# Output projection once per two pairs of heads, one copy for two query tiles, row sums from a ones column

**Profiler page.** How to read it: one execution, slowest core, us unless ns; L and a number is a source line. 1 busy time by engine, 2 the same in 40 slices (tenths; PEclk the granted TensorE clock), 3 DMA queues, 4 the chain that set the end, 5 groups by cost and what they waited for, 6 DMA issues and landing times. The chain is left out here.

```text
span 3837.8 us, 90136 instructions
## 1 busy us (share of the span) xinstructions
PE 3487.9 (91%) x29924; PEld 3139.4 (82%) x29924; DVE 3004.0 (78%) x4884; ACT 2364.0 (62%) x5622; POOL 820.8 (21%) x830
## 2 busy tenths in 40 slices
PE   0899996999999899989989998998999999599998
PEld 0799995888788788878878887887888888499998
DVE  7899984777877777777777777777777777599996
ACT  1454543776677677667767766776776777344544
POOL 2223221111122112112211211221121121123232
PEclk9999998999999999999999999999999999799999
DMA  6111114444535444443544444454444444211110
GB/s 211 64 53 55 55 36 125 107 102 106 131 95 119 104 116 114 110 116 96 119 103 116 114 109 116 99 121 98 116 114 103 111 110 110 91 41 51 57 49 34
DMA packets 162617, 374.13 MB, mean 97 GB/s; under 512 B 19696, under 2 KB 61552, under 8 KB 161776
## 3 DMA queue, kind: packets, MB, share of 16 engines
q1 hardware_dynamic: 162288, 370.30, 37.4%
HBM read 129.31 MB, written 39.58 MB: 44 GB/s over the span
## 5 line engine op out<-in xcount | busy, mean ns | idle before, releaser
L1234 ACT ACTIVATE at_eT_hi<-at_t_ps 128x512 f16<-128x512 f32 (+3 forms) x1536 | 744.1, 491 | 529.1 <-PE at_t_ps L1146 492.9
L1315 DVE SCALAR_TENSOR_TENSOR at_eT_lo<-at_t_ps,at_eT_hi 128x512 f16<-128x512 f32 (+3 forms) x1536 | 827.1, 552 | 157.0 <-ACT at_eT_hi L1234 125.3
L1226 ACT ACTIVATE at_e_rows<-at_s_ps,at_neg_max 128x1024 f32<-128x1024 f32 (+7 forms) x1024 | 768.0, 750 | 145.1 <-DVE at_neg_max L1309 144.6
L1309 DVE TENSOR_REDUCE at_neg_max<-at_s_ps 128x1 f32<-128x1024 f32 (+7 forms) x1024 | 767.7, 750 | 41.2 <-PE at_s_ps L1136 31.7
L1146 PE MATMUL at_t_ps<-at_ident,at_e_rows 128*128 128x128 f32 x4608 | 771.5, 276 | 0.3 <-DVE at_eT_lo L1315 0.3
L1132 PE MATMUL at_s_ps<-at_kh_st,at_q_st 128*128 128x512 f32 (+2 forms) x1536 | 582.9, 380 | 78.7 <-ACT at_e_rows L1226 51.5
L1160 PE MATMUL at_o_ps<-at_v_cols,at_eT_hi 128*128 128x130 f16 x4608 | 607.8, 221 | 26.8 <-ACT at_o_raw L1242 26.7
L1160 PE MATMUL at_o_ps<-at_v_cols,at_eT_lo 128*128 128x65 f16 x4608 | 566.5, 192 | 0.0
L1146 PEld LDWEIGHTS at_t_ps<-at_ident,at_e_rows 128*128 128x128 f32 x4608 | 505.0, 141 | 16.8 <-issue 0.9
L1133 PE MATMUL at_s_ps<-at_kl_st,at_q_st 128*128 128x512 f32 (+2 forms) x1536 | 515.9, 343 | 0.0
L1160 PEld LDWEIGHTS at_o_ps<-at_v_cols,at_eT_hi 128*128 128x128 f16 x4608 | 433.4, 98 | 52.5 <-ACT at_o_raw L1242 25.7
(11 more groups left out here) (184 smaller groups left out, 7333.6 us busy)
## 6 DMA issues: line engine op xcount, KB each, us to landing
at_kh_st<-at_k_hi SPq DMA_DIRECT2D x256, 256.0 KB, 4.4
at_kl_st<-at_k_lo SPq DMA_DIRECT2D x256, 256.0 KB, 5.8
at_w_qk<-w_qk_split SPq DMA_DIRECT2D x65, 512.0 KB, 6.1
at_q_st<-at_q_hi SPq DMA_DIRECT2D x128, 256.0 KB, 3.7
at_q_st<-at_q_lo SPq DMA_DIRECT2D x128, 256.0 KB, 4.9
at_w_v<-w_v_split SPq DMA_DIRECT2D x66, 256.0 KB, 5.7
at_w_out<-w_out_split SPq DMA_DIRECT2D x64, 256.0 KB, 5.7
ffn_x_rows<-in_L_attn_query_dram SPq DMA_DIRECT2D x32, 256.0 KB, 2.8
```

What stands on the lines that cost most here:

```text
L1226: nc.scalar.activation(e_rows[:, n % 4, :w], s_ps[n % 2][:, col:col + w], ACT.Exp, bias=neg_max[:, n % 4:n % 4 + 1], accum_out=e_sum[:, pa ...
L1234: nc.scalar.activation(eT[0][:, i % EBUF, :count * P], t_ps[i % TBUF][:, :count * P], ACT.Copy, scale=PSCALE).then_inc(sem("eT_hi"), 1)
L1309: nc.vector.tensor_reduce(neg_max[:, n % 4:n % 4 + 1], s_ps[n % 2][:, col:col + P * (j + 1)], AX.X, ALU.max, negate=True).then_inc(sem("ma ...
L1315: nc.vector.scalar_tensor_tensor(out=eT[1][:, i % EBUF, :count * P], in0=t_ps[i % TBUF][:, :count * P], scalar=PSCALE, in1=eT[0][:, i % EB ...
```

**Starting point.**

| what | value |
|---|---|
| time, median of 3 runs | 3839.13 us (3835.46 to 3842.64) |
| the profiled execution's own time | 3839.61 us |
| its span | 3837.8 us |
| TensorE matmul busy (PE) | 3487.9 us, 91% |
| VectorE busy (DVE) | 3004.0 us, 78% |
| ScalarE busy (ACT) | 2364.0 us, 62% |
| GpSimd busy (POOL) | 820.8 us, 21% |
| copies of the value sums, L1242 | 1024, 285 ns each |

**Reference program.**

```python
x = x + 0.5 * ffn(layernorm(x))
x = x + attn(layernorm(x))
x = x + 0.5 * ffn(layernorm(x))

def attn(query):                          # S = 1024, 16 heads of 64
    q, k, v = (split_heads(query @ W) for W in (Wq, Wk, Wv))
    w = softmax(einsum('bhqd,bhkd->bhqk', q, k) / 64 + causal)
    mask = clip((arange(S) + span_val * S) / 33, 0, 1)      # by key and head
    w = w * mask
    w = w / (sum(w, -1) + 1e-8)
    out = einsum('bhqk,bhkd->bhqd', w, v)
    return merge_heads(out) @ Wo
```

**Change tried.** The output of two pairs of heads is kept turned side by side, and the product with Wo is made once for both: four pieces of twelve matmuls in every even pair in place of four pieces of six matmuls in every pair, the sum over the two pairs being made in PSUM. The weights come by one load for two pairs. Odd pairs have v, even pairs wo, and both have their ten side pieces in new slots; the last pair of a batch has fourteen where it had eighteen. The value columns get a column of ones among the high parts (and one of zeros among the low), so that the row sum of e comes out of the value product, and the exponential no longer writes a row sum; the value product has 132 and 66 columns, where it had 130 and 65. Two units share the PSUM bank of the value sums, side by side, and one copy takes both. The steps of the normalisation stand behind groups 4 and 7, where they stood behind 7 and 8.

```diff
-VCOLS = 2 * (DH + 1)
-VPART = (VCOLS, DH + 1)
+VHI = DH + 2
+VCOLS = 2 * VHI
+VPART = (VCOLS, VHI)
 CHUNK = 512
 GROUP = CHUNK // P
 
 ORDER = (7, 0, 5, 1, 6, 3, 4, 2)
 UNITS = [(a, j) for a in range(2) for j in ORDER]
 GROUPS = [(n, k0, min(GROUP, j + 1 - k0)) for n, (a, j) in enumerate(UNITS) for k0 in range(0, j + 1, GROUP)]
-NORM = (7, 8)
-ROWS_FROM = 8
-
-SLOTS = (0, 2, 4, 6, 8, 10, 11, 13, 15, 17, 19, 20, 21, 22)
-FRESH_SLOTS = (0, 1, 3, 4, 5, 7, 8, 10, 11, 12, 14, 15, 16, 18, 20, 21, 22, 23)
+NORM = (4, 7)
+ROWS_FROM = 11
+
+WO_SLOTS = (0, 2, 4, 7, 9, 11, 13, 16, 19, 21)
+V_SLOTS = (0, 2, 4, 7, 9, 11, 13, 16, 20, 22)
+FRESH_SLOTS = (0, 1, 2, 4, 6, 8, 9, 11, 12, 14, 16, 17, 19, 22)
 NU, NG = len(UNITS), len(GROUPS)
 LAST_GROUP = {n: i for i, (n, _, _) in enumerate(GROUPS)}
 LAG = 3
+OSET, OBUF = 2, 1
+NO = NU // OSET
...
-    pieces = q + k if after else [None] * 4
-    if fresh:
-        pieces = turn_x + q + k + v
-    if not fresh:
-        pieces += v[:2] if values and after else [None] * 2
-    pieces += turn_o + wo if before else [None] * 6
-    if not fresh:
-        pieces += v[2:] if values and after else [None] * 2
+    pieces = (turn_x if fresh else []) + (q + k if after else [None] * 4) + (turn_o if before else [None] * 2)
+    if values:
+        pieces += v if after else [None] * 4
+    else:
+        pieces += wo if before else [None] * 4
     slots = {i: [] for i in range(NG)}
-    for i, piece in zip(FRESH_SLOTS if fresh else SLOTS, pieces, strict=True):
+    for i, piece in zip(FRESH_SLOTS if fresh else V_SLOTS if values else WO_SLOTS, pieces, strict=True):
...
-        w_out = [sb(f"w_out{i}", [P, 2, HID], F32R) for i in range(2)]
+        w_out = sb("w_out", [P, 2, 2, HID], F32R)
...
-        e_sum = sb("e_sum", [P, 2, NU])
...
-        o_ps = pb("o_ps", [P, CHUNK])
+        o_ps = [pb(f"o_ps{i}", [P, CHUNK]) for i in range(OBUF)]
...
-                sp.wait_ge(sem("wo_added"), g * 4 - 4 + AHEAD["wo_added"])
-                sp.dma_start(w_out[par][:].rearrange("p s n -> p (s n)").bitcast(F32),
-                             dram["wo"][r].rearrange("p s n -> p (s n)")).then_inc(sem(f"w_out{par}"), 16)
+                    sp.wait_ge(sem("wo_added"), g * 2 + AHEAD["wo_added"])
+                    sp.dma_start(w_out[:].rearrange("p h s n -> p (h s n)").bitcast(F32),
+                                 dram["wo"][twin - 1].rearrange("p h s n -> p (h s n)")).then_inc(sem("w_out"), 16)
...
+            for vc in v_cols:
+                nc.gpsimd.memset(vc[:, :, :, DH + 1], 1.0).then_inc(sem("v_ones"), 1)
+                nc.gpsimd.memset(vc[:, :, :, VCOLS - 1], 0.0).then_inc(sem("v_ones"), 1)
...
 
-                pool.wait_ge(sem("o_copied"), g * NU + (NU + AHEAD["o_copied"]))
-                nc.gpsimd.tensor_tensor(o_sum[:], o_raw[:, :, :DH + 1], o_raw[:, :, DH + 1:], ALU.add).then_inc(sem("o_sum"), 1)
+                pool.wait_ge(sem("o_copied"), g * NO + (NO + AHEAD["o_copied"]))
...
                     pe.wait_ge(sem("oT_lo"), 2 * gp + 2)
-                    pe.wait_ge(sem(f"w_out{par_p}"), weights_count(gp, par_p))
+                    pe.wait_ge(sem("w_out"), gp * 8 + 8)
+                passes = [(half, s, t) for half in range(2) for s, t in ((0, 0), (0, 1), (1, 0))]
                 for jj in range(2):
-                    passes = ((0, 0), (0, 1), (1, 0))
-                    for i, (s, t) in enumerate(passes):
-                        last = nc.tensor.matmul(side_ps[:, jj * HID:(jj + 1) * HID], oT[s][:, 2 * c + jj, :], w_out[par_p][:, t, :],
-                                                start=i == 0, stop=i == 2)
+                    for i, (half, s, t) in enumerate(passes):
+                        last = nc.tensor.matmul(side_ps[:, jj * HID:(jj + 1) * HID], oT[s][:, half, 2 * c + jj, :], w_out[:, half, t, :],
+                                                start=i == 0, stop=i == len(passes) - 1)
                 last.then_inc(sem("wo_done"), 1)
...
-                if k0 == 0:
-
-                    pe.wait_ge(sem("o_copied"), g * NU + (n + AHEAD["o_copied"]))
+                if k0 == 0 and n % OSET == 0:
+
+                    pe.wait_ge(sem("o_copied"), g * NO + (n // OSET - OBUF + 1 + AHEAD["o_copied"]))
+                slot = int(j > UNITS[n ^ 1][1])
+                o = o_ps[n // OSET % OBUF][:, slot * VCOLS:(slot + 1) * VCOLS]
                 for b in range(count):
                     for s in range(2):
-                        last = nc.tensor.matmul(o_ps[:, :VPART[s]], eT[s][:, i % EBUF, b * P:(b + 1) * P], v_cols[par][:, k0 + b, a, :VPART[s]],
+                        last = nc.tensor.matmul(o[:, :VPART[s]], eT[s][:, i % EBUF, b * P:(b + 1) * P], v_cols[par][:, k0 + b, a, :VPART[s]],
                                                 start=k0 + b == 0 and s == 0, stop=k0 + b == j and s == 1)
...
-                nc.scalar.activation(e_rows[:, n % 4, :w], s_ps[n % 2][:, col:col + w], ACT.Exp, bias=neg_max[:, n % 4:n % 4 + 1],
-                                     accum_out=e_sum[:, par, a * QT + j:a * QT + j + 1]).then_inc(sem("exp_done"), 1)
+                nc.scalar.activation(e_rows[:, n % 4, :w], s_ps[n % 2][:, col:col + w], ACT.Exp, bias=neg_max[:, n % 4:n % 4 + 1]).then_inc(sem("exp_done"), 1)
...
             def copy_out(n, g):
-                a, j = UNITS[n]
+
+                if n % OSET == 0:
+                    return
+                a, j0, j1 = UNITS[n][0], *sorted((UNITS[n - 1][1], UNITS[n][1]))
                 act.wait_ge(sem("value_done"), g * NG + (LAST_GROUP[n] + 1 + AHEAD["value_done"]))
-                if n == 0:
+                if n == 1:
 
                     act.wait_ge(sem("o_sum"), g + AHEAD["o_sum"])
-                nc.scalar.activation(o_raw[:, a * QT + j, :], o_ps[:, :VCOLS], ACT.Copy).then_inc(sem("o_copied"), 1)
+                nc.scalar.activation(o_raw[:, a * QT + j0:a * QT + j1 + 1:j1 - j0, :],
+                                     o_ps[n // OSET % OBUF][:, :2 * VCOLS].rearrange("p (u d) -> p u d", d=VCOLS), ACT.Copy).then_inc(sem("o_copied"), 1)
 
...
-                    nc.vector.scalar_tensor_tensor(out=den[:], in0=e_sum[:, par, :], scalar=SUM_EPS * PSCALE, in1=o_sum[:, :, DH],
+                    nc.vector.scalar_tensor_tensor(out=den[:], in0=o_sum[:, :, DH + 1], scalar=SUM_EPS, in1=o_sum[:, :, DH],
                                                    op0=ALU.mult, op1=ALU.add).then_inc(sem("den"), 1)
```

More of the change, by code:

```diff
@@ L702 @@
 PIECES = ("x_turn", "q", "k", "v", "o_turn", "wo")
-AHEAD = {"exp_done": 2, "eT_lo": TBUF, "value_done": NG + 1, "o_copied": 1, "wo_added": 5, "v_cols": 2, "turned": NG,
+AHEAD = {"exp_done": 2, "eT_lo": TBUF, "value_done": NG + 1, "o_copied": OBUF, "wo_added": 5, "v_cols": 2, "turned": NG,
          "o_sum": 1}
@@ L752, in store @@
                 else:
-                    sp.dma_start(dram["wo"][:, :, part, :].rearrange("r p n -> p r n"),
-                                 t.rearrange("p (r n) -> p r n", n=HID)).then_inc(sem(f"kept{order}"), 16)
+                    for half in range(2):
+                        sp.dma_start(dram["wo"][:, :, half, part, :].rearrange("t p n -> p t n"),
+                                     t.rearrange("p (t h n) -> p t h n", h=2, n=HID)[:, :, half, :]).then_inc(sem(f"kept{order}"), 16)
     def stored(sp):
-        for order, count in enumerate((128, 128, 128, 32)):
+        for order, count in enumerate((128, 128, 128, 64)):
             sp.wait_ge(sem(f"kept{order}"), count)
@@ L873, in attention @@
         e_rows = sb("e_rows", [P, 4, SEQ])
-        e_sum = sb("e_sum", [P, 2, NU])
         eT = [sb(f"eT_{part}", [P, EBUF, CHUNK], F16) for part in ("hi", "lo")]
         o_raw = sb("o_raw", [P, NU, VCOLS])
-        o_sum = sb("o_sum", [P, NU, DH + 1])
+        o_sum = sb("o_sum", [P, NU, VHI])
         den, rden = (sb(n, [P, NU]) for n in ("den", "rden"))
         o_norm = sb("o_norm", [P, QT, 2, DH])
-        oT = [sb(f"oT_{part}", [P, QT, P], F32R) for part in ("hi", "lo")]
+        oT = [sb(f"oT_{part}", [P, 2, QT, P], F32R) for part in ("hi", "lo")]
         ident, ident_b, causal = sb("ident", [P, P]), sb("ident_b", [P, P], BF16), sb("causal", [P, P], BF16)
@@ L883, in attention @@
         t_ps = [pb(f"t_ps{i}", [P, CHUNK]) for i in range(TBUF)]
-        o_ps = pb("o_ps", [P, CHUNK])
+        o_ps = [pb(f"o_ps{i}", [P, CHUNK]) for i in range(OBUF)]
         side_ps = pb("side_ps", [P, CHUNK])
-        start_ps = [side_ps, t_ps[0], t_ps[1], o_ps]
+        start_ps = [side_ps, t_ps[0], t_ps[1], o_ps[0]]
         block = ctx.enter_context(nc.Block())
@@ L940, in store_acc @@
             def store_acc(b, count):
-                sp.wait_ge(sem("wo_added"), count * (4 * PAIRS) + AHEAD["wo_added"])
+                sp.wait_ge(sem("wo_added"), count * (4 * TWINS) + AHEAD["wo_added"])
                 sp.dma_start(seq_rows(dst, b), acc[:]).then_inc(sem("stored"), 16)
@@ L1010, in values @@
```

(49 more changed lines are left out.)

**Predicted.** The prediction took TensorE to bound the attention stage. Its terms, -30 - 30 - 10 + 6 = -64 us, and a little for hidden stalls, gave 3,772 us, between 3,725 and 3,812; faster 0.91, the same 0.05, slower 0.04.

**After the run.** Run time went down by 3.5%.

| | before | after |
|---|---|---|
| time, median | 3840.24 us (3835.46 to 3842.64, 4 runs) | 3706.64 us (3703.92 to 3708.66, 4 runs) |
| span of the profiled execution | 3837.8 us | 3704.5 us |
| TensorE matmul busy | 3487.9 us, 91% | 3460.5 us, 93% |
| VectorE busy | 3004.0 us, 78% | 2913.8 us, 79% |
| ScalarE busy | 2364.0 us, 62% | 2278.6 us, 62% |

The kernel is faster by 133.6 us: ratio 0.9648, 95% interval 0.9636 to 0.9660. TensorE runs the same number of matmuls (29,924) in both.

A forecast was written before the change was run, and what follows sets the result against it.

The forecast's parts named there:

- the smaller waits between side pieces: Attention stage: other TensorE waits between side pieces, now further apart, may give 10 us.
- What bounds the kernel: Attention stage: TensorE bounds, busy 938 of 1,000 us; ScalarE or VectorE savings count only where they shorten its 62 us waits.
- The places of the side pieces: Side-piece slots in attention: 30 us less from output-projection additions at a batch's end, 10 us from other side-piece waits.
- all such stalls: TensorE matmuls: a little less time for stalls hidden by modelled matmul ends, beyond the -64 us sum.
- The waits for exponentials: TensorE waits for ScalarE's exponentials, 17.1 us in 1,000: two thirds gone, 30 us less over the attention stage.
- The copies: ScalarE's copies of value sums: wait of 9.6 us taken half as often, but behind short tiles, 110 ns longer; no gain.
- the feared slowdown: Longer copy behind a short tile: TensorE waits 0.35 us more in 512 sets, 180 us, about 3,885 us; slower 0.04.
- The additions beside the next x: Output-projection additions beside the turning of x, once a batch, 12.1 us: 32 us less, 28 if only seven batches.
- The wider columns: Value product: three more columns per value block, 4,608 blocks, at about half a nanosecond a column, cost 6 us.

**Why the direction was right and the size half of the truth.**

The kernel became 133.6 us faster; 67 were forecast. The main cause is the new places of the side pieces (projections, turnings and sums that all go through one PSUM bank): with the old slot tables put back, and the rest of the change kept, 84.8 of the 133.6 us are lost. (The order of the pieces stayed new in that run, so two of the four v pieces of every other pair, and v and the output's turning in a batch's last pair, did not return to their exact old places.)

The projection once per two pairs makes room for the new places, with ten pieces in each ordinary pair where every other pair had fourteen; with eight smaller projection pieces instead of four in every other pair 109.4 us are lost, which more additions and closer pieces share in a way that no run separates. What the projection's change gives without the new places can only be estimated, on the assumption that the parts add up: 48.8 us less than before with the old tables, minus 6.5 for the row sums from a ones column alone and 29.2 for the common copy alone, leaves some 13 us. That lies at a batch's end: with the old tables the seven batch ends last 627.2 us and with the common copy alone 653.4, while two ordinary pairs last 79.36 us and 79.14, so the rarer additions by themselves gave these nothing.

The idle times of TensorE show where the forecast was short. Scaled to the whole attention stage (2.67 times 1,000 us, an estimate) they shrink by 46 us for exponentials (30 were counted), 27 for the additions (30), 15 for the smaller waits between side pieces (10) and 26 for copies (0). All idle time of TensorE, 62 and 18 us in 1,000, makes 117 of the 133.6 us; the other 17 stand in no row of idle time.

- **What bounds the kernel.** Said: TensorE, so that only what shortens its waits counts. That held. Its idle time in 1,000 us of attention fell from 62 to 18 us. The row sums from a ones column gave 6.5 us alone, the common copy 29.2 and the projection with its places 98.2, which add up to the whole.
- **The places of the side pieces (the step that failed in size).** Said: 30 us for the additions and 10 for other waits between side pieces. Measured with the projection and its places alone: 98.2 us. Three things were missing. First, the places in the ordinary pairs were given a part of those 10 us only, and the old tables in these alone cost 58.1 us: two of them then last 79.38 us against 76.90. Second, only part of that stands in any row of waits: the same 722 matmuls are busy 77.47 us with the old tables and 76.60 with the new, which we read as short stalls behind modelled ends. The forecast added 3 us for all such stalls; 0.87 us in every two ordinary pairs are an estimated 0.87 x 24 = 21 us. The Trainium skill states in "Perfetto Trace Analysis", section "Tensor Engine Instruction (MATMUL, LD_WEIGHTS)", that the profiler estimates a matmul's end and does not observe it; two busy times, 77.47 and 76.60 us, for the same work agree with that. Third, the waits for exponentials belong here as well (next point).
- **The waits for exponentials.** Said: 30 of their 46 us go because the accumulator's reading (the row sum that each exponential wrote), 212 ns, goes and ScalarE is relieved by 114 us in 1,000. They do go in the end, but mainly for another reason, so that a term of about the right size stood on the wrong step. Without the row sums alone they fell from 17.1 to 12.5 us in 1,000 and the time by 6.5 us; with the projection and its places alone, ScalarE's work unchanged, they fell to 3.6. Putting the row sums back into the kernel after costs 8.3 us. The reading's row of 212 ns overlaps the exponential before and the instruction behind: it costs ScalarE some 81 ns. The copies' rows overlap too, 90 us less by the rows (1,024 of 284 ns, 512 of 393) but 26.7 us less busy time with the common copy alone. So ScalarE was relieved by 85.4 us in the whole kernel, where 114 in 1,000 would be some 300.
- **The copies.** Said: no gain, since the common copies would stand behind the short tiles where the copy is late, and be 110 ns longer. The length was right (393 ns for twice the columns, 284 before), the place was wrong: the late copy was the one behind the one-tile tail of a five-tile unit, and that is the copy that the shared bank saves. With the common copy alone the kernel took 29.2 us less and the wait, 9.6 us in 1,000 or 26 us in all, was gone. This was also the step on which the feared slowdown stood; its sum doesn't come out either, since 180 us on top of the forecast are 3,952 and not 3,885. The Trainium skill says in "Perfetto Trace Analysis", section "Optimizing Scalar/DVE Operations", that each ScalarE operation has a fixed cost and that larger operations help where the engine is saturated; one copy of 393 ns in place of two of 284 agrees with the fixed cost, but the gain came from a wait on the path, with ScalarE busy only 69% of the stretch.
- **The additions beside the next x.** Said: they stand in the last pair of a batch, with the turning of x. In fact 3.5 of the 4.1 us of the batch's end that was read stand in the pair behind it, where VectorE normalises the next x. The amount was about right (12.1 us in 1,000 before, 1.9 after), and so was the reason, a side bank that is emptied late. The old table at the batch's end alone costs 19.4 us, without a wait for additions over the side bank, so there the places count for more than these waits; the start of the next x's normalisation was put back in the same run and is not told apart.
- **The wider columns.** 6 us were counted for 132 and 66 columns instead of 130 and 65. No run isolates them. In two ordinary pairs the two groups of value matmuls are busy 19.0 and 17.7 us before and after, so that nothing shows of a cost beyond the last digit, and that digit would hide some 2 us in the whole kernel for each group.

**What to carry to other kernels.**

Where one engine is full and many small pieces of work share one bank, the places of these pieces in the common order can be worth more than the instructions saved: first thin the pieces out, then spread them, and look for the gain in the period of one round of the loop, not in the rows of waits, which miss the short stalls. A saved instruction counts by how much earlier the instruction behind it starts, not by the length of its own row. A saved hand-over between engines counts only where one of them was waiting for it. Ahead of merging copies, look at which copy it is that somebody waits for.

**What the runs showed of the hardware that was not expected.**

Reading ScalarE's accumulator is a row of 212 ns, but overlaps both neighbours and costs 81 ns of the engine (83.1 us of busy time for 1,024 exponentials). The kernel lost 8.3 us with it.

The granted clock can fall after a short stall. At the end of the second batch TensorE stands still for 3.0 us, put down to "issue", until 1,309.20 us. Kernel before, busy time in stretches of 2 us from there on:

```profile
1308.00:1310.00 2.00, 0.80 (x2) 0.71 (x3) 0.25 (x1) 0.00 (x0) 0.00 (x0) 0.67 0.04 12
1310.00:1312.00 2.00, 2.00 (x13) 1.75 (x13) 1.26 (x2) 0.06 (x1) 0.00 (x0) 0.50 0.02 4
1312.00:1314.00 2.00, 2.00 (x15) 1.68 (x14) 0.69 (x1) 0.66 (x2) 0.00 (x0) 0.98 0.00 0
```

The granted clock is 0.50 there, the lower of its two levels (1.2 GHz), for some 3 us. The last pair of a batch without and with such a stop, kernel before, first and second batch:

```profile
930.96:981.46 50.50, 45.24 (x401) 39.28 (x400) 35.26 (x62) 31.19 (x82) 7.79 (x8) 1.00 0.40 100
1262.47:1316.46 53.99, 46.65 (x401) 40.38 (x400) 35.37 (x62) 31.12 (x82) 7.79 (x9) 0.97 0.38 95
```

Of the 3.5 us between them 1.4 are busy time of the same 401 matmuls, so that much goes with the lower clock, and the rest is idle time. The stop does not always bring it. In the kernel before, all five stops, of 3.0 to 3.3 us, were followed by it. In the kernel after, the first batch has no stop and its last pair takes 42.5 us; the next five have stops of 2.3 to 2.8 us, and their last pairs take 45.1 to 47.2 us. Three of these five show the lower clock, two don't:

```profile
1548.58:1595.68 47.10, 43.82 (x379) 38.10 (x380) 32.29 (x58) 28.86 (x58) 7.88 (x9) 0.96 0.42 103
2181.73:2227.18 45.45, 42.24 (x379) 36.81 (x380) 32.29 (x58) 28.86 (x58) 7.87 (x9) 1.00 0.43 106
```

Both had a stop of 2.7 us; why the clock fell behind one and not behind the other is open.
